# Layer norms by batch with one power, two early loads of x, the context half of the gates first, one bias matmul per bank

## The diff under test

- tail_a, rs and what hangs on them are done for one batch at a time; the semaphores count batches.
- rs takes the powers of both layer norms from the variance in one instruction.
- xn keeps only what the transposes read: all features of the first 128 tokens, the first 128 features of the others. The last features' transposes become matmuls with the identity over all 128 rows.
- x of pairs 1 and 2 is loaded into the tile prob, which is not yet in use; before, that of pair 1 went into xn, and that of pair 2 waited for x_in.
- The gates begin with the context half and then wait for the transposed x.
- The output bias is put into a whole bank by one matmul; further rows of ob_r hold the bias in the layout of the other bank.
- All PLAN lists are new. They hold 32 warm matmuls in place of 39.

```diff
     "tensor": """
-        0.xt.0.0 0.xt.0.1 0.warm.7 0.xt.1.0 0.xt.1.1 0.gate 1.xt.0.0 0.gsum 1.xt.0.1 1.xt.1.0 1.xt.1.1 1.warm.7 1.gate 0.cols 1.gsum 0.sx.0.0 0.sx.0.1
-        0.sx.0.2 0.sx.0.3 0.sx.1.0 0.sx.1.1 0.sx.1.2 0.sx.1.3 0.warm.8 0.u.0.0 0.u.0.1 0.u.0.2 0.u.0.3 0.u.1.0 2.xt.0.0 0.u.1.1 0.u.1.2 0.u.1.3
...
+        0.xt.0.0 0.xt.0.1 0.warm.6 0.xt.1.0 0.xt.1.1 0.warm.3 0.gate 1.xt.0.0 0.gsum 1.xt.0.1 1.warm.7 1.xt.1.0 1.xt.1.1 1.warm.3 1.gate 1.warm.3
+        1.gsum 0.cols 0.sx.0.0 0.sx.0.1 0.sx.0.2 0.sx.0.3 0.sx.1.0 0.u.0.0 0.u.0.1 0.sx.1.1 0.u.0.2 0.u.0.3 0.sx.1.2 1.cols 0.sx.1.3 2.xt.0.0 0.u.1.0
...
+        7.pt.1.3 7.pv.0 7.pv.1 7.warm.4 7.o.0 7.o.1
     "vector": """
-        0.xs.0 0.gw 0.xs.1 1.xs.0 1.xs.1 0.lsg 0.scan 2.xs.0 1.lsg 2.xs.1 1.scan 0.sx.0.0 0.sx.0.1 0.sx.0.2 0.sx.0.3 0.ustat.0.0 0.sx.1.0 0.ustat.0.1
-        0.sx.1.1 0.ustat.0.2 0.sx.1.2 0.ustat.0.3 0.sx.1.3 0.ustat.1.0 0.ustat.1.1 0.ustat.1.2 0.ustat.1.3 0.tail_a 0.cen.0 0.cen.1 0.nrm.0 1.sx.0.0
...
+        0.xs.0 0.xs.1 1.xs.0 0.gw 1.xs.1 2.xs.0 0.lsg 0.scan 2.xs.1 1.lsg 0.bias 1.scan 0.sx.0.0 0.sx.0.1 0.sx.0.2 0.sx.0.3 0.ustat.0.0 0.sx.1.0
+        0.ustat.0.1 0.sx.1.1 0.ustat.0.2 0.sx.1.2 0.ustat.0.3 0.sx.1.3 0.tail_a.0 0.ustat.1.0 0.cen.0 0.ustat.1.1 0.nrm.0 0.ustat.1.2 0.x1s.0
...
@@ -217,10 +219,12 @@
...
-        r1, rp1, r2, rtmp, off1, off2 = (sb(n, [P, G]) for n in ("r1", "rp1", "r2", "rtmp", "off1", "off2"))
-        xn = sb("xn", [P, G, D])
-        x_of = [xn if p == 1 else x_in for p in range(PAIRS)]
+        r12, off12 = (sb(n, [P, PB, 2, T]) for n in ("r12", "off12"))
+        rp1, neg_mean = (sb(n, [P, G]) for n in ("rp1", "neg_mean"))
+        xn_a = sb("xn_a", [P, PB, D])
+        xn_b = sb("xn_b", [P, PB, P])
@@ -239,15 +243,18 @@
+        ahead = [prob[:, b].rearrange("p s u k -> p (s u k)").rearrange("p (g d) -> p g d", g=G) for b in range(PB)]
+        x_of = [ahead[p - 1] if 1 <= p <= PB else x_in for p in range(PAIRS)]
...
@@ -340,10 +347,10 @@
             def ldx(p, b):
-                if p > 1:
-                    q = 0 if p == 2 else p - 1
+                if p > PB:
+                    q = 0 if p == PB + 1 else p - 1
...
@@ -438,36 +446,37 @@
...
-            def tail_a(p):
-                pool.wait_ge(u_var, p + 1)
-                wait(pool, x1_ready, 2 * p)
-                pool.tensor_tensor(u_rs[:].rearrange("p g h -> p (g h)"), u_var_s[:].rearrange("p g h -> p (g h)"), minus_half[:], ALU.pow).then_inc(u_rstd, 1)
-            def rs(p):
-                pool.wait_ge(x1_ready, 2 * p + 2)
-                wait(pool, x12_ready, 2 * p)
-                own.link(rsqrt(r1[:], mv1[:, :, 1], EPS_X, G))
-                own.link(pool.tensor_tensor(rtmp[:], r1[:], r1[:], ALU.mult))
-                own.link(pool.tensor_tensor(rtmp[:], rtmp[:], mv1[:, :, 1], ALU.mult))
-                own.link(rsqrt(r2[:], rtmp[:], EPS_FFN, G))
-                pool.tensor_scalar(rp1[:], r1[:], 1.0, 1.0, ALU.mult, ALU.add)
-                pool.tensor_tensor(r2[:], r2[:], r1[:], ALU.mult)
-                own.link(pool.tensor_scalar(rtmp[:], mv1[:, :, 0], -1.0, 0.0, ALU.mult, ALU.add))
-                pool.tensor_tensor(off1[:], rtmp[:], r1[:], ALU.mult)
-                pool.tensor_tensor(off2[:], rtmp[:], r2[:], ALU.mult).then_inc(rs_ready, 1)
+            def tail_a(p, b):
+                g = slice(b * T, (b + 1) * T)
+                pool.wait_ge(u_var, 2 * p + b + 1)
+                wait(pool, x1_ready, 2 * p - 1 + b if p else 0)
+                pool.tensor_tensor(u_rs[:, g].rearrange("p t h -> p (t h)"), u_var_s[:, g].rearrange("p t h -> p (t h)"), minus_half[:, 0:T * NH], ALU.pow).then_inc(u_rstd, 1)
+            def rs(p, b):
+                g = slice(b * T, (b + 1) * T)
+                pool.wait_ge(x1_ready, 2 * p + b + 1)
+                wait(pool, x12_ready, 2 * p - 1 + b if p else 0)
+                own.mark(pool.tensor_scalar(r12[:, b, 0], mv1[:, g, 1], 1.0, EPS_X, ALU.mult, ALU.add))
+                own.link(pool.tensor_scalar(r12[:, b, 1], mv1[:, g, 1], 1.0 + EPS_FFN, EPS_X * EPS_FFN, ALU.mult, ALU.add))
+                r = r12[:, b].rearrange("p k t -> p (k t)")
+                own.link(pool.tensor_tensor(r, r, minus_half[:, 0:2 * T], ALU.pow))
+                own.mark(pool.tensor_scalar(rp1[:, g], r12[:, b, 0], 1.0, 1.0, ALU.mult, ALU.add))
+                own.link(pool.tensor_scalar(neg_mean[:, g], mv1[:, g, 0], -1.0, 0.0, ALU.mult, ALU.add))
+                own.mark(pool.tensor_tensor(off12[:, b, 1], neg_mean[:, g], r12[:, b, 1], ALU.mult))
+                pool.tensor_tensor(off12[:, b, 0], neg_mean[:, g], r12[:, b, 0], ALU.mult).then_inc(rs_ready, 1)
             def xn_step(p, b):
-                pool.wait_ge(rs_ready, p + 1)
+                pool.wait_ge(rs_ready, 2 * p + b + 1)
                 wait(pool, n_ready, 2 * p)
-                if p == 0:
-                    pool.wait_ge(xqt_ready, 8)
-                for g in range(b * T, (b + 1) * T):
-                    ins = pool.tensor_scalar(xn[:, g], xr[p % 2][:, g], r2[:, g:g + 1], off2[:, g:g + 1], ALU.mult, ALU.add)
-                ins.then_inc(xn_ready, 1)
+                pool.tensor_scalar(xn_a[:, b], xr[p % 2][:, b * T], r12[:, b, 1, 0:1], off12[:, b, 1, 0:1], ALU.mult, ALU.add)
+                pool.tensor_scalar(xn_b[:, b], xr[p % 2][:, b * T + 1, 0:P], r12[:, b, 1, 1:2], off12[:, b, 1, 1:2], ALU.mult, ALU.add).then_inc(xn_ready, 1)
             def x12(p, b):
-                for g in range(b * T, (b + 1) * T):
-                    ins = pool.tensor_scalar(xr[p % 2][:, g], xr[p % 2][:, g], rp1[:, g:g + 1], off1[:, g:g + 1], ALU.mult, ALU.add)
+                pool.wait_ge(xn_ready, 2 * p + b + 1)
+                for t in range(T):
+                    g = b * T + t
+                    ins = pool.tensor_scalar(xr[p % 2][:, g], xr[p % 2][:, g], rp1[:, g:g + 1], off12[:, b, 0, t:t + 1], ALU.mult, ALU.add)
                 ins.then_inc(x12_ready, 1)
...
@@ -489,10 +498,12 @@
...
-            ones_zeroed = own.mark(dve.memset(ones_r[:].bitcast(F32), 0.0))
+            for k in range(2):
+                ones_zeroed = own.mark(dve.memset(ones_r[k][:].bitcast(F32), 0.0))
             own.after(ones_zeroed)
-            for row in (0, F_ROW):
-                ins = dve.memset(ones_r[row:row + 1].bitcast(F32), 1.0)
+            for k in range(2):
+                for row in (2 * k * F_ROW, (2 * k + 1) * F_ROW):
+                    ins = dve.memset(ones_r[k][row:row + 1].bitcast(F32), 1.0)
...
@@ -505,11 +516,14 @@
...
                 own.link(dve.tensor_copy(ob_r[0:1], ob_raw))
-                dve.tensor_tensor(ob_r[F_ROW:F_ROW + 1], ob_raw, ob_r[0:1].bitcast(F32), ALU.subtract)
+                own.link(dve.tensor_tensor(ob_r[F_ROW:F_ROW + 1], ob_raw, ob_r[0:1].bitcast(F32), ALU.subtract))
+                for row in (0, F_ROW):
+                    for lo, hi in ((0, S), (S, S + P), (S + P, D)):
+                        dve.tensor_copy(ob_r[2 * F_ROW + row:2 * F_ROW + row + 1, lo:hi], ob_r[row:row + 1, 0:hi - lo])
...
@@ -547,35 +561,36 @@
...
-                stats_done[p] = own.mark(ins)
-            def tail_a(p):
-                own.after(stats_done[p])
-                s = um[:, :, :, DH]
-                own.link(dve.tensor_tensor(u_dif[:], ustat[:, :, :, 1], ustat[:, :, :, 4], ALU.subtract))
...
+                stats_done[p, b] = own.mark(ins)
+            def tail_a(p, b):
+                own.after(stats_done[p, b])
+                g = slice(b * T, (b + 1) * T)
+                norm, dif, var, mean = (t[:, g] for t in (u_norm, u_dif, u_var_s, u_mean))
+                s = um[:, g, :, DH]
...
+                dve.tensor_tensor(var, var, norm, ALU.add).then_inc(u_var, 1)
...
@@ -782,14 +797,14 @@
             def gate(p):
                 dst = bank.free(("gate",), p)
-                pe.wait_ge(xqt_ready, 4 * p + 4)
                 pe.wait_ge(kx_loaded[p % 2], 32 * (p // 2 + 1))
                 if p == 0:
                     pe.wait_ge(gate_ready, 1)
                 for c in range(C):
-                    mm(dst[c * GT:(c + 1) * GT], gate_w[:, c], xq_t[p % 2][:, c].rearrange("p b i -> p (b i)"), True, False)
+                    mm(dst[c * GT:(c + 1) * GT].rearrange("p (b i) -> p b i", b=PB), gate_w[:, C + c], kx_t[p % 2][:, c:PB * C:C], True, False)
+                pe.wait_ge(xqt_ready, 4 * p + 4)
                 for c in range(C):
-                    ins = mm(dst[c * GT:(c + 1) * GT].rearrange("p (b i) -> p b i", b=PB), gate_w[:, C + c], kx_t[p % 2][:, c:PB * C:C], False, True)
+                    ins = mm(dst[c * GT:(c + 1) * GT], gate_w[:, c], xq_t[p % 2][:, c].rearrange("p b i -> p (b i)"), False, True)
                 full(ins)
             def gsum(p):
@@ -829,13 +844,13 @@
                 early = dst[:, 0:S].rearrange("p (e b i) -> p b e i", e=2, b=PB)
                 for b in range(PB):
                     if k == 0:
```

(51 more changed lines are left out.)

145 lines of the change are left out of this document (65 added, 80 removed).

## The computation

```
h  = layernorm(x)                                   # x: 16 x 256 x 512, over the last axis
# 1. mLSTM attention, 4 heads of 128: queries h, keys and values from ctx
ig, fg = concat(h, ctx, ctx) @ gate kernels + biases # 256 x 4 each
cs     = cumsum(log_sigmoid(fg))
log_D  = cs_i - cs_j + ig_j  (j <= i, else -inf);  m = max_j log_D
C      = (q k^T / sqrt(128)) * exp(log_D - m)
hs     = C / (max(|sum_j C|, exp(-m)) + 1e-6) @ v
x      = x + layernorm_per_head(hs) * outnorm_scale
# 2. attention, 8 heads of 64, over 4 groups of 64 tokens; group e uses only
#    the first 512 / 2**e features
n  = layernorm(x) * norm_w + norm_b
q, k, v = n[:, group e, :m] @ w[:, :m].T + b         # m = 512, 256, 128, 64
a  = softmax(q k^T * 512**-0.5) @ v                  # over all 256 tokens
o  = a[:, group e, :m] @ o_w[:m, :m] + o_b[:m]       # zero beyond feature m
out = x + (layernorm(x) + o)
```

## Baseline

| | before |
|---|---|
| median of 3 runs (lowest, highest) | 472.14 us (469.24, 472.75) |
| the profiled execution: its time, its span | 470.15 us, 468.4 us |
| mean granted TensorE clock | 0.998 of full speed |
| busy: TensorE, VectorE, ScalarE, GpSimd | 440.6, 286.6, 293.9, 253.6 us |
| TensorE busy in 0 to 20, and in 440 to 468.4 us | 9.28, 22.26 us |
| TensorE busy in 100 to 200, 200 to 300, 300 to 400 us | 100.00, 99.84, 99.44 us |
| share of the chain that ended last: TensorE, GpSimd, VectorE | 75%, 9%, 8% |

### One profiled run, no edit

How to read it: one execution, slowest core, us unless ns; L and a number is a source line. 1 busy time by engine, 2 the same in 40 slices (tenths; PEclk the granted TensorE clock), 3 DMA queues, 4 the chain that set the end, 5 groups by cost and what they waited for, 6 DMA issues and landing times.

```text
span 468.4 us, 9253 instructions
## 1 busy us (share of the span) xinstructions
PE 440.6 (94%) x3070; PEld 332.8 (71%) x3070; DVE 286.6 (61%) x836; ACT 293.9 (63%) x801; POOL 253.6 (54%) x434
## 2 busy tenths in 40 slices
...
DMA packets 49620, 55.51 MB, mean 119 GB/s; under 512 B 2276, under 2 KB 35108, under 8 KB 49573
## 3 DMA queue, kind: packets, MB, share of 16 engines
...
## 4 chain that ended last, share of the span: by engine, by line
PE 75%; POOL 9%; DVE 8%; issue 2%; DMA 2%; ACT 2%; DVEq 0%; ACTq 0%; POOLq 0%
PE gen L769 58%; PE attn L769 7%; PE gen L922 5%; PE gen L780 2%; DVE xr L596 2%; DVE um L583 2%; POOL x_off L422 1%; POOL u_rs L444 1%; DMA mb<-m_rows 1%; POOL xn L465 1%; DVE stat L602 1%; POOL x_in L429 1%; POOL r L417 1%; DMA x_in<-in_x 1%; POOL prob L478 1%
## 5 line engine op out<-in xcount | busy, mean ns | idle before, releaser
L478 POOL TENSOR_SCALAR prob<-prob,p_inv 128x256 f32<-128x256 f32 x128 | 63.1, 513 | 91.4 <-DVE p_inv L617 91.3
L612 DVE TENSOR_REDUCE neg_max<-attn 128x4 f32<-128x1024 f32 x32 | 39.0, 1220 | 60.6 <-PE attn L769 60.5
L737 ACT ACTIVATE prob<-attn,neg_max 128x256 f32<-128x256 f32 x128 | 59.0, 489 | 10.7 <-DVE neg_max L612 10.5
L769 PE MATMUL gen<-n,wk 128*128 128x256 f32 (+1 forms) x320 | 61.3, 339 | 0.0
L769 PE MATMUL gen<-wv,n 128*128 128x512 f32 x128 | 60.6, 596 | 0.0
L769 PE MATMUL gen<-vx,mb 128*128 128x129 f32 x384 | 52.9, 277 | 2.1 <-DVE mb L542 2.0
L769 PEld LDWEIGHTS gen<-n,wk 128*128 128x128 f32 x320 | 49.2, 191 | 7.5 <-issue 3.9
L769 PEld LDWEIGHTS gen<-vx,mb 128*128 128x128 f32 x384 | 48.0, 192 | 5.8 <-issue 3.1
L643 ACT ACTIVATE prob_t<-gen 128x512 f32<-128x512 f32 x64 | 37.9, 602 | 19.5 <-PE gen L922 19.2
L542 DVE SCALAR_TENSOR_TENSOR mb<-gen,mb 128x384 f32<-128x384 f32 x56 | 30.9, 554 | 30.5 <-PE gen L769 23.4
L643 ACT ACTIVATE um<-gen 128x258 f32<-128x258 f32 x64 | 24.7, 391 | 34.5 <-PE gen L769 34.0
...
## 6 DMA issues: line engine op xcount, KB each, us to landing
...
```

The source lines that it names most:

```text
L478: ins = pool.tensor_scalar(prob[:, b, s, u], prob[:, b, s, u], p_inv[:, b, j, u, i:i + 1], 1.0, ALU.mult, ALU.mult)
L612: dve.tensor_reduce(neg_max[:, b, j].rearrange("p u i -> p (u i)"), attn[n % 2][:].rearrange("p u (i k) -> p u i k", i=2), AX.X, ALU.max, ...
L737: ins = act.activation(prob[:, b, 2 * j + i, u], attn[n % 2][:, u, i * S:(i + 1) * S], ACT.Exp, bias=neg_max[:, b, j, u, i:i + 1], accum_o ...
L769: return pe.matmul(dst, lhs, rhs, start=first, stop=last, skip_group_check=True)
```

## Expected

The prediction took TensorE to bound the kernel, busy 440.6 of 468.4 us. Its terms, 2.5 (bias) + 1 (warm-up) + 3 (earlier normalised tile) + 1 (gates) = 7.5 us, gave 464.5 us, range 457 to 471.

## Measured

The edit cost 1.3% of the run time.

The changed kernel takes 477.6 us in the median of 4 runs (477.08 to 478.61), the kernel before 471.82 us (469.24 to 472.75): a ratio of 1.0134, 95% interval 1.009 to 1.0178. It is slower by 5.8 us. The profiled execution took 477.9 us with a span of 475.7 us, 7.3 us more than before.

The account below looks back on a forecast made before the run.

Parts of the forecast that it names:

- The step that failed: TensorE from 100 to 400 us: hardly a gap, so there only work taken off TensorE counts.
- The case named for the other side: Start and between pairs: doubled VectorE statistics and new interleaving delay sx evictions, gaps grow, about 478 us; slower by over 1%: 0.10.
- The bias matmuls and the warm matmuls: TensorE work removed: bias rows 12.4 to 7.6 us, about 2.5 us counted; 32 warm-up matmuls instead of 39, 1 us.
- The transposes over the full tile: Transposes on TensorE: taken as neutral, with no gain or loss counted.
- The start: From 20 to 70 us: 3 of 9 us of TensorE gaps filled by the earlier normalised tile; gates give about 1 us.
- The gates: At the start: the context half, done while the last transposes are copied out, gives about 1 us.
- The norms by batch: First pair's norm chain, 41.7 to 64.9 us: by batch with one power, its end could come up to 10 us earlier.

## Review

### Why the prediction was wrong

The prediction was 464.5 us (457 to 471), 7.5 us faster; the kernel became 5.8 us slower, 471.8 to 477.6 us (ratio 1.0134, 1.009 to 1.0178).

**The main cause is the new order of the steps.** With the old lists under the new code the kernel took 471.62 us, a ratio to the kernel before of 1.0022 (0.9995 to 1.0049). In the new order TensorE idles 8.5 us from 100 to 440 us instead of 1.5. It waits for the normalised tile, or for the eviction of a query-key product that stands behind the norms on VectorE. Between a pair's last value matmul (u) of the first attention and the transposes of its normalised tile the old lists give TensorE 22.5 to 29.7 us of other work (pairs 2 to 7), the new ones 12.4 to 14.7 us. The chain of norms needs 13.6 to 16.2 us there, so it ends too late in each of these pairs, by 0.6 to 1.5 us. GpSimd's wide steps beside and ahead of the chain account for much of this lateness: cut to 8 columns, with the lists unchanged and the rest of those tiles left uncomputed, they left 1.8 us of idle time and 470.87 us.

**The second cause is the start.** TensorE waits 5.65 us for the first such eviction and then runs at half the clock. With the wait filled by warm matmuls and by the three query-key products that the old list had there, the kernel took 475.27 us, 2.3 us less. The eviction itself began at 35.04 us, before at 32.71: ahead of it VectorE now prepares the output bias (28.30 to 31.17 us), which the old list had at 63 us. No run moves that step alone. Taken off together, the 6.7 us of the short GpSimd steps and the 2.3 us of the filled wait would leave about 468.6 us: an estimate that adds the two runs' gains; no run has both.

**The step that failed** was the first: that from 100 to 400 us TensorE has hardly a gap, so that only work taken off it counts there. That was true of the old lists. It is a property of the order, not of the kernel, and the change replaced every list. I took the stretch as safe and looked for gains and risks at the start; in the new order TensorE's idle time from 100 to 440 us grew by 7.0 us, and the whole profiled span by 7.3. The case named for the other side (VectorE's doubled operations and the new interleaving delay the evictions that TensorE waits for, gaps grow at the start and open between pairs, 478 us) came near what happened and deserved more than the 0.10 given to a slower kernel. That it met the time to half a microsecond is luck in part: of the waits after 100 us, 4.9 us are for the normalised tile, which it did not name, and 3.1 us for the evictions. Of its two halves the interleaving did it: with the old lists VectorE was busy 300.6 us instead of 286.6, and the time did not move.

**The bias matmuls and the warm matmuls:** the rows came out as worked out, the bias's down by 4.7 us (12.4 to 7.7), of which I had counted 2.5, and the warm matmuls' by 1.0 (10.5 to 9.5), of which I had counted 1. What the time gained by either, no run shows by itself.

**The transposes over the full tile** were taken as neutral and are not. As matmuls they take 64 records and 8.5 us, as transposes they took 32 and 5.4 us. By these rows that takes back 3.1 of the 4.7 us that the bias gave.

**The start** was to give 3 us from an earlier normalised tile and 1 us from the gates. The first tile came later, at 67.3 us instead of 64.9. With the stall filled it came at 65.2 us, still not earlier; with the old lists under the new code, at 61.3 us. The gates gave nothing: the sum of the gates began at 17.57 us, before at 17.59, as the new list puts three warm matmuls where the time was freed. With the stall filled the kernel was, by an estimate from the traces, 1.9 us ahead of the kernel before at 99 us, about half of what had been counted.

**The norms by batch** shortened the chain only in the new order (13.6 to 16.2 us from the last u matmul; with the old lists under the new code 22.1 to 26.1, before 21.4 to 26.6), and it was worth nothing where it counted: latency that other work covers is not time. The new order also has wide GpSimd steps beside VectorE's norms. Eight norm instructions take 2.19 us with GpSimd idle and 3.43 us beside three wide GpSimd steps; the busy time of these instructions rose from 36.8 to 45.1 us, and to 39.4 with the old lists. The small head-norm statistics in front of them slow too: pair 3's took 2.60 us beside wide GpSimd steps and 1.39 us with those steps cut to 8 columns. The Trainium skill ("SBUF — State Buffer", section "Who interferes with whom") says that a VectorE instruction with two SBUF inputs contends with a GpSimd instruction that reads SBUF, and that one with at most one SBUF input, outside VectorE's 2-port modes, does not. The trace agrees: the norms read two tiles in SBUF, and the eviction of the query-key product, whose first input is in PSUM, is unchanged (549 ns, before 554).

**What stays open** is how the 6.7 us won by the short GpSimd steps divide between VectorE's slowed instructions, the waiting in GpSimd's own queue, and GpSimd's having less to do at all. Moving four of the wide steps into idle places won 2 us and left 6.4 us of idle time; moving the decay selections as well cost 24 us (501.54 us), since the next pair needs them.
